# Inverting 16x16 blocks on two engines, and placing the inverse with ScalarE copies, in an 8-core linear-attention layer

## The chip, the cores and the metric

The kernel runs on the 8 cores of one Trainium2 chip. Every core runs the same program on its own share of the tokens, and no core waits for another. The metric is the device time in microseconds of the slowest core. The engines of a core are named as in the profile: PE is TensorE (PEld its weight loads), DVE is VectorE, ACT is ScalarE, POOL is GpSimd, SP is SyncE, which issues every DMA here.

## The reference

One layer: a layer norm, a gated delta rule (linear attention with 16 key heads and 32 value heads of 128), a small mixture-of-experts feed-forward network whose activated output gates the attention's, and a residual.

```python
x = L0_attn_hidden_states                      # 4 x 512 x 256
xn = _layernorm(x)
s = _L0_attn_ref(xn, ...)                      # below
g = _silu(_L0_ffn_ref(xn, ...))                # router, 8 experts of 176, a shared one of 704
return x + s * g

# _L0_attn_ref
mixed = hidden_states @ W_qkv                  # then a causal convolution of 4 taps, silu, split in q, k, v
z = (hidden_states @ W_z).reshape(B, T, NV, DV)
beta = jax.nn.sigmoid(hidden_states @ W_b)
g = -jnp.exp(A_log) * jax.nn.softplus(a + dt_bias)
q = _l2norm(q) * DK ** (-0.5)
k = _l2norm(k)
def step(S, xs):                               # over the tokens
    S = S * jnp.exp(gt)[..., None, None]
    kS = jnp.einsum('bhk,bhkv->bhv', kt, S)
    S = S + bt[..., None, None] * kt[..., :, None] * (vt - kS)[..., None, :]
    o = jnp.einsum('bhk,bhkv->bhv', qt, S)
var = jnp.mean(o * o, axis=-1, keepdims=True)
o = o * jax.lax.rsqrt(var + 1e-06) * norm_w * _silu(z)
return o.reshape(B, T, value_dim) @ W_out
```

## The kernel before

A core computes 256 tokens of one sequence, and runs the recurrence over 512 (four chunks of 128) to have the state. It handles 16 heads one after the other, each with two value heads, so a head has 8 units (2 value heads x 4 chunks). Everything is float32.

The recurrence is solved by chunk: with B the strictly triangular matrix of decayed and scaled key products of a unit (`bmat`, made by `b_of_head` from the key products and `decay_b`), the inverse of 1 - B is needed. It is built up from small blocks:

- `store_b`, `load_b`: `bmat` goes to DRAM and its 64 diagonal blocks of 16x16 come back, one per partition (`b16`).
- `mask_blocks`, `invert8` on DVE: the two 8x8 halves of each block are inverted by 13 small operations in a row.
- `invert16_w`, `invert16_x` (`product16`): two products of 8x8 matrices per block, each a multiplication to 64x512 elements and a sum over the last 8, give the corner of the 16x16 inverse `x16`.
- `store_x`, `load_x`: through DRAM again, to 32-column blocks `xq` spread over 128 partitions; `transpose_blocks` on DVE makes `xqT`.
- `merge_w`, `merge_x` on PE with `take_merge` on ACT and `merge` on DVE: from 16 to 32. `join_w`, `join_x`, `take_join`, `join`: from 32 to 64. `halves_w`, `halves_x`, `take_halves`, `halves`: from 64 to 128.
- `place`: the diagonal blocks are copied by six DMAs per head from `xq` and `xqT` into `inv` and `invT`, from which PE reads them in `halves_w` and `solve`.

Then per chunk i: `read_state`, `residual`, `solve`, `take_updates`, `add_to_state`, `new_state`; for the core's own two chunks also `query_state`, `attend`, `output`. The outputs are gated and scaled on POOL (`gate_outputs`, `output_norms`, `scale_outputs`), transposed (`gated_transpose`, `take_transposes`) and projected (`project_out`, summed by `add_out`). Ahead of all that stand `project` (four matrices a head: j is q, k, v, v), the taps of the convolution (`first_tap` on ACT, `taps` on DVE) and `silu`. The feed-forward network (`hidden`, `down`) fills gaps at the start and at the end.

The query norm before: ACT squares q by channel (`q_squares` writes into `conv`), PE sums over channels with a column of ones (`q_norm`, L556), DVE adds the epsilon (`q_square`, L1401), POOL takes the power.

Each engine works in its own fixed order. The order is written out as a loop over steps with one condition per function, `live(s - k)` meaning that head s - k is handled at this step:

```python
            for s in STEPS:
                if live(s - 2):
                    transpose_blocks(s - 2)
                if live(s - 3):
                    residual(s - 3, 2)
```

A function waits on semaphores for what it reads and for the buffers it writes. So an instruction whose input is late holds back all that stands behind it on its engine, and the SP queue likewise holds back all later DMAs.

Of the kernel before, what the change touches and what calls it, by code (L numbers as in the profile page):

```python
# [7 lines left out]
ALU = mybir.AluOpType  # L8
ACT = mybir.ActivationFunctionType
AX = mybir.AxisListType  # L10

P = 128
# [61 lines left out]
def layer_block(nc, dram, out):  # L74
# [9 lines left out]
    with ExitStack() as ctx:  # L84
# [3 lines left out]
        def sem(name):  # L88
# [79 lines left out]
        o_squares = sb("o_squares", [P, REP * P])  # L168
        k_squares = sb("k_squares", [P, NC_, P])
# [40 lines left out]
        zeroed, half_in, inv_in = (sem(s) for s in ("zeroed", "half_in", "inv_in"))  # L210
# [12 lines left out]
        tap_done, beta_done, qt_done, b_done, m_done, v_done, xq_done, xqT_done = (  # L223
            sem(s) for s in ("tap_done", "beta_done", "qt_done", "b_done", "m_done", "v_done", "xq_done", "xqT_done"))
# [9 lines left out]
        X16 = 2 + 2 * (R - 2) + 4  # L234
# [21 lines left out]
        def _(sp):  # L256
# [69 lines left out]
            def load_b(h):  # L326

                c = counts(h)
                if h:
                    sp.wait_ge(x16_done, c(X16) - X16 + 1)  # L330
# [17 lines left out]
            def load_x(h):  # L348

                c, before = counts(h), counts(h - 1)  # L350
                sp.wait_ge(half_in, before(64))
                sp.wait_ge(inv_in, before(32))
# [4 lines left out]
            def place(h):  # L357

                c, before = counts(h), counts(h - 1)
                if h == 0:  # L360
                    sp.wait_ge(zeroed, 4)
                sp.wait_ge(u_ps, before(4))
                sp.wait_ge(w64_ps, c(1))
                sp.wait_ge(half_in, c(64))
                sp.wait_ge(inv_in, c(32))
                sp.wait_ge(xqT_done, c(XT) + XT)
# [7 lines left out]
            for signal in (b_stored, b_in, x_stored, x_in16, half_in, inv_in):  # L374
                sp.sem_inc(signal, BASE)
            for s in STEPS:
                if live(s - 1) and s > 1:
                    load_b(s - 1)
                if live(s - 2):
                    place(s - 2)  # L380
                if s == -5:
                    first_loads()
# [1494 lines left out]
```

## Time and profile before

| | us |
|---|---|
| runs of the kernel before | 547.03, 549.86, 552.61 (median 549.86) |
| the profiled execution's own time | 544.95 |
| its span on the profiled core 4 | 542.9 |
| spans of the eight cores | 532.2 to 542.9 |
| mean granted TensorE clock of the cores | 0.967 to 0.990 |
| PE, DVE, ACT, POOL busy | 487.6, 433.6, 241.4, 181.9 |

The profile is of one execution. The span is from the first to the last instruction of the core; the execution's own time has some 2 us more around it. Busy times of matmuls contain the filling of the pipeline, so that PE at 96% of a stretch has hardly room.

### The profile page before, as it was taken

How to read it: one execution, taken by the hardware profiler on the slowest of the kernel's cores; microseconds unless marked ns; L12 is line 12 of the kernel's file. 1: busy time of each engine (PE TensorE's matmuls, PEld its weight loads, DVE VectorE, ACT ScalarE, POOL GpSimd, SP SyncE). 2: the span in 40 equal slices, each digit the busy share in tenths (PEclk: the TensorE clock that was granted, in tenths of full speed). 3: DMA queues.
4: the chain of work that ended last, by engine and by line, in shares of the span. 5: the costliest groups of instructions: out<-in, count | busy, mean ns of one | idle time of the engine just before them, and what ended most of it. 6: DMA issues, size and time to landing. Idle time of an engine off the chain costs nothing.

```text
span 542.9 us, 15837 instructions; the slowest of 8 cores (532.2 to 542.9 us)
## 1 busy us (share of the span) xinstructions
PE 487.6 (90%) x5836; PEld 379.2 (70%) x5836; DVE 433.6 (80%) x1025; ACT 241.4 (44%) x728; POOL 181.9 (34%) x249
## 2 busy tenths in 40 slices
PE   0989987879899999999989999999999999988896
PEld 0768755668686868686857777767776777777775
DVE  4637998486899999999997999999999999975331
ACT  0354333344363636363634454545454545452421
POOL 2001440312516161616141616161616161613302
PEclk9989997986999999999998999999999999999999
DMA  7722434731734443335333434334443431322200
GB/s 181 275 61 98 126 74 68 136 74 54 174 97 98 124 98 96 98 96 128 95 91 100 112 100 123 100 92 121 104 125 84 112 82 34 82 34 55 56 0 20
DMA packets 109094, 52.62 MB, mean 97 GB/s; under 512 B 78793, under 2 KB 99163, under 8 KB 108763
## 3 DMA queue, kind: packets, MB, share of 16 engines
q1 hardware_dynamic: 109019, 51.62, 38.0%
q8 instruction: 47, 0.77, 0.6%
q14 instruction: 28, 0.23, 0.2%
HBM read 38.55 MB, written 9.91 MB: 89 GB/s over the span
## 4 chain that ended last, share of the span: by engine, by line
PE 68%; DVE 12%; issue 6%; ACT 6%; DMA 5%; SPq 1%; POOL 0%; DVEq 0%; ACTq 0%; POOLq 0%
PE rps L545 15%; PE rps L720 6%; PE rps L749 5%; PE rps L683 5%; PE rps L663 4%; PE rps L506 4%; PE rps L701 3%; DVE conv L1377 3%; PE rps L518 3%; PE rps L648 3%; PE rps L655 3%; PE rps L692 3%; PE rps L711 2%; DMA x_units<-x 2%; DMA xq<-x_units 2%
## 5 line engine op out<-in xcount | busy, mean ns | idle before, releaser
L1377 DVE SCALAR_TENSOR_TENSOR conv<-rps,w_in,conv 128x509 f32<-128x509 f32 (+2 forms) x192 | 130.3, 678 | 4.6
L545 PE MATMUL rps<-xnT,w_in 128*128 128x512 f32 (+1 forms) x256 | 113.8, 569 | 7.8 <-ACT gatedT L1110 7.3
L1768 POOL TENSOR_TENSOR gated<-o,z 128x512 f32<-128x512 f32 x16 | 30.2, 1884 | 187.3 <-DVE o L1537 187.3
L545 PEld LDWEIGHTS rps<-xnT,w_in 128*128 128x128 f32 x256 | 48.8, 201 | 37.5 <-issue 34.5
L1710 POOL TENSOR_TENSOR decay_b<-decay,beta_k 128x512 f32<-128x512 f32 x32 | 32.6, 1040 | 92.4 <-DVE beta_k L1391 51.5
L1078 ACT ACTIVATE upd<-rps 128x256 f32<-128x256 f32 x64 | 24.7, 386 | 68.0 <-PE rps L683 68.0
L1720 POOL TENSOR_TENSOR kw<-k_tok,wsuf_b 128x512 f32<-128x512 f32 x32 | 35.8, 1137 | 45.3 <-PE rps L701 45.3
L994 ACT ACTIVATE conv<-rps,w_in 128x512 f32<-128x512 f32 x64 | 40.2, 628 | 5.3 <-PE rps L545 5.3
L1511 DVE SCALAR_TENSOR_TENSOR resid<-rps,prep,v 128x128 f32<-128x128 f32 x96 | 28.5, 338 | 12.8 <-PE rps L663 12.7
L683 PEld LDWEIGHTS rps<-resid,inv 128*128 128x128 f32 x192 | 29.6, 197 | 11.3 <-DVE resid L1511 7.8
L1409 DVE TENSOR_TENSOR_SCAN decay<-step_rows,starts 128x1024 f32<-128x1024 f32 x16 | 36.9, 2309 | 0.0
L720 PE MATMUL rps<-w_z,xnT 128*128 128x256 f32 x128 | 36.8, 411 | 0.0
L1040 ACT ACTIVATE wq<-rps 128x256 f32<-128x256 f32 x16 | 6.2, 385 | 67.3 <-PE rps L612 67.3
L701 PE MATMUL rps<-upd,kw 128*128 128x128 f32 x192 | 31.1, 285 | 4.7 <-ACT upd L1078 4.7
L663 PE MATMUL rps<-state,qkT 128*128 128x256 f32 x96 | 31.5, 409 | 3.9 <-DVE state L1523 2.5
L683 PE MATMUL rps<-resid,inv 128*128 128x128 f32 x192 | 30.5, 283 | 1.5 <-DVE resid L1511 1.5
L749 PE MATMUL rps<-w_out,gatedT 128*128 128x256 f32 x128 | 31.7, 390 | 0.0
L701 PEld LDWEIGHTS rps<-upd,kw 128*128 128x128 f32 x192 | 25.6, 194 | 8.4 <-issue 8.3
L1523 DVE SCALAR_TENSOR_TENSOR state<-state,prep,rps 128x128 f32<-128x128 f32 x64 | 18.9, 337 | 15.7 <-PE rps L701 15.6
L1046 ACT ACTIVATE wq<-rps 128x256 f32<-128x256 f32 x16 | 6.2, 385 | 50.7 <-PE rps L629 50.7
L749 PEld LDWEIGHTS rps<-w_out,gatedT 128*128 128x128 f32 x128 | 23.2, 189 | 3.2
L648 PEld LDWEIGHTS rps<-invT,bmat 64*64 64x64 f32 x256 | 17.1, 142 | 10.0 <-issue 7.5
(177 smaller groups left out, 1106.2 us busy)
## 6 DMA issues: line engine op xcount, KB each, us to landing
w_in<-in_w_in SPq DMA_DIRECT2D x16, 520.0 KB, 4.1
step_rows<-g_rows SPq DMA_DIRECT2D x16, 512.0 KB, 5.0
b_units<-bmat SPq DMA_DIRECT2D x16, 512.0 KB, 3.2
w_z<-in_w_z SPq DMA_DIRECT2D x16, 256.0 KB, 2.9
w_out<-in_w_out SPq DMA_DIRECT2D x16, 256.0 KB, 3.3
xq<-x_units SPq DMA_DIRECT2D x16, 128.0 KB, 2.9
inv<-xq SPq DMA_DIRECT2D x64, 32.0 KB, 2.1
wd<-in_ffn_down SPq DMA_DIRECT2D x5, 384.0 KB, 4.0
```

Source lines behind the costliest of these rows:

```text
L545: done = nc.tensor.matmul(ps[PROJ_BANK[j]][:, 0:T - t0], w_in[h % 2][:, k * 4 * P + j * P:k * 4 * P + (j + 1) * P], xnT[:, k, t0:T], start ...
L648: done = nc.tensor.matmul(ps[TRI][H:P, u * H:(u + 1) * H], bmat[h % 2][0:H, u, H:P], invT[0:H, u, :], start=True, stop=True)
L663: nc.tensor.matmul(ps[SCAN][:, 0:REP * P], qkT[h % 3][:, 1, i * C:(i + 1) * C], state[:, :], start=True, stop=True).then_inc(ks_ps, 1)
L683: done = nc.tensor.matmul(ps[SCAN][:, g * P:(g + 1) * P], inv[h % 2][:, g * NC_ + i, :], rhs, start=True, stop=True)
L701: done = nc.tensor.matmul(ps[SCAN][:, (REP + g) * P:(REP + g + 1) * P], kw[h % 2][:, g * NC_ + i, :], upd[:, g * P:(g + 1) * P], start=Tru ...
L720: done = nc.tensor.matmul(ps[Z_BANK][:, i * D:(i + 1) * D], xnT[:, k, T0 + i * C:T0 + (i + 1) * C], w_z[h % 2][:, k, :], start=(k == 0), s ...
L749: done = nc.tensor.matmul(ps[OUT_BANK][:, i * D:(i + 1) * D], gatedT[:, g, i * C:(i + 1) * C], w_out[h % 2][:, g, :], start=(g == 0), stop ...
L994: nc.scalar.activation(conv[:, j, span(j)], src, ACT.Copy, scale=w_in[h % 2][:, TAPS + j * KC + KC - 1:TAPS + (j + 1) * KC]).then_inc(conv ...
L1377: nc.vector.scalar_tensor_tensor(dst, src, w_in[h % 2][:, k:k + 1], dst, ALU.mult, ALU.add).then_inc(tap_done, 1)
L1409: nc.vector.tensor_tensor_scan(decay[h % 2][:, :, :].rearrange("p u t -> p (u t)"), step_rows[:, :], starts[:, :], 0.0, ALU.mult, ALU.add) ...
L1710: nc.gpsimd.tensor_tensor(decay_b[:, us, :], decay[h % 2][:, us, :], beta_k2[:, us].unsqueeze(2).to_broadcast([P, NC_, C]), ALU.mult).then ...
L1720: nc.gpsimd.tensor_tensor(kw[h % 2][:, us, :], k_tok[:, :, :], wsuf_b[:, us].unsqueeze(2).to_broadcast([P, NC_, P]), ALU.mult).then_inc(kw ...
```

## The change

Four things, and a new order on every engine.

1. `product16` moves from DVE to POOL. The sum over 8 elements is no longer one reduction but three additions, of 4 and 4, 2 and 2, and 1 and 1 columns. `invert8` stays on DVE and counts on a semaphore of its own (`x8_done`).
2. `place` is no longer six DMAs but six ACT copies, counted by `place_done`.
3. The query norm: PE transposes q (four instructions for two chunks), ACT squares from PSUM with a sum along the row, POOL adds the epsilon. `q_square` on DVE goes.
4. The loops over steps of all five engines are written in another order.

```diff
-                for rows in BLOCKS[:2]:
-                    sp.dma_start(invT[rows, :, rows], xqT[h % 2][rows, :, :]).then_inc(half_in, 16)
-                for rows in BLOCKS[2:]:
-                    sp.dma_start(inv[h % 2][rows, :, rows], xq[h % 2][rows, :, :]).then_inc(half_in, 16)
-                for rows in BLOCKS[:2]:
-                    sp.dma_start(inv[h % 2][rows, :, rows], xq[h % 2][rows, :, :]).then_inc(inv_in, 16)
...
+            def place(h):
+
+                c, before, to = counts(h), counts(h - 1), inv[h % 2]
+                if h == 0:
+                    act.wait_ge(zeroed, 4)
+                act.wait_ge(u_ps, before(4))
+                act.wait_ge(w64_ps, c(1))
+                act.wait_ge(xqT_done, c(XT) + XT)
+                for rows in BLOCKS[:2]:
+                    nc.scalar.activation(invT[rows, :, rows], xqT[h % 2][rows, :, :], ACT.Copy).then_inc(place_done, 1)
+                for rows in BLOCKS[2:] + BLOCKS[:2]:
+                    nc.scalar.activation(to[rows, :, rows], xq[h % 2][rows, :, :], ACT.Copy).then_inc(place_done, 1)
...
-                for i in range(C0, NC_):
-                    at = NORM + i - C0
-                    done = nc.tensor.matmul(ps[PROJ_BANK[0]][:, at:at + 1], conv[:, 0, i * C:(i + 1) * C], cst[:, ONES:ONES + 1],
-                                            start=True, stop=True)
+                pe.wait_ge(mixed_done, c(4) + 2)
+                for i in range(NO):
+                    done = nc.tensor.transpose(ps[PROJ_BANK[0]][:, i * C:(i + 1) * C], qkT[h % 3][:, 0, (C0 + i) * C:(C0 + i + 1) * C], ident)
...
-                nc.scalar.activation(conv[:, 0, span(0)], qkT[h % 3][:, 0, span(0)], ACT.Square).then_inc(sq_done, 1)
+                for i in range(NO):
+                    done = nc.scalar.activation(q_square_out[:, i, :], ps[PROJ_BANK[0]][:, i * C:(i + 1) * C], ACT.Square, accum_out=q_sq[:, i:i + 1])
...
-                nc.vector.tensor_tensor(p16[:, :, :, :], left.unsqueeze(2).to_broadcast([N16, R, R, R]),
-                                        right.rearrange("p k j -> p j k").unsqueeze(1).to_broadcast([N16, R, R, R]), ALU.mult).then_inc(x16_done, 1)
-                n += 1
-                dve.wait_ge(x16_done, c(X16) + n)
-                nc.vector.tensor_reduce(to, p16[:, :, :, :], AX.X, ALU.add).then_inc(x16_done, 1)
...
+                pool.wait_ge(x8_done, c(X8) + X8)
+                pool.wait_ge(x16_done, c(X16) + n)
+                nc.gpsimd.tensor_tensor(p16[:, :, :, :], left.unsqueeze(2).to_broadcast([N16, R, R, R]),
+                                        right.rearrange("p k j -> p j k").unsqueeze(1).to_broadcast([N16, R, R, R]), ALU.mult).then_inc(x16_done, 1)
+                for m in (4, 2):
+                    n += 1
+                    pool.wait_ge(x16_done, c(X16) + n)
+                    nc.gpsimd.tensor_tensor(p16[:, :, :, 0:m], p16[:, :, :, 0:m], p16[:, :, :, m:2 * m], ALU.add).then_inc(x16_done, 1)
+                n += 1
+                pool.wait_ge(x16_done, c(X16) + n)
+                nc.gpsimd.tensor_tensor(to, p16[:, :, :, 0], p16[:, :, :, 1], ALU.add).then_inc(x16_done, 1)
```

The first place is POOL, where a head of the middle of the run is handled. kw is `weighted_k`, decay_b the decays that `b_of_head` needs, gated `gate_outputs` and `scale_outputs`, o_t to o_r the output norms. Before:

```order
L1720 TENSOR_TENSOR kw<-k_tok,wsuf_b 128x512 x2
L1768 TENSOR_TENSOR gated<-o,z 128x512
L1754 TENSOR_TENSOR o_t<-o_sq,q_mean 128x4
L1756 TENSOR_TENSOR o_t<-o_t,eps 128x4
L1758 TENSOR_TENSOR o_n<-o_t,mhalf 128x4
L1760 TENSOR_TENSOR o_r<-o_n,q_scale 128x4
L1710 TENSOR_TENSOR decay_b<-decay,beta_k 128x512 x2
L1732 TENSOR_TENSOR k_norm<-k_t,half 128x4
L1776 TENSOR_TENSOR gated<-gated,o_r 128x512
```

After, POOL again from the weighted keys on; p, w and x on these rows are the products of the 16x16 inverse:

```order
L1683 TENSOR_TENSOR kw<-k_tok,wsuf_b 128x512 x2
L1722 TENSOR_TENSOR k_norm<-k_t,half 128x4
L1702 TENSOR_TENSOR p<-x,bn 64x512
L1707 TENSOR_TENSOR p<-p 64x64x4
L1707 TENSOR_TENSOR p<-p 64x64x2
L1710 TENSOR_TENSOR w<-p 64x64
L1702 TENSOR_TENSOR p<-w,x 64x512
L1707 TENSOR_TENSOR p<-p 64x64x4
L1707 TENSOR_TENSOR p<-p 64x64x2
L1710 TENSOR_TENSOR x<-p 64x8x8
L1760 TENSOR_TENSOR gated<-o,z 128x512
L1673 TENSOR_TENSOR decay_b<-decay,beta_k 128x512 x2
```

The eight operations of the products stand between the key norms and the gating of an older head, and ahead of the next head's decay_b.

The second place is PE from the first merge product to the state update of chunk 2, in the middle of the run. xqT,bmat with x32 is `merge_w`, xq,wq is `merge_x`, xqT,bmat with x16 is `join_w`, w_z the gate's projection, cst,gated the transposes of the gated outputs, upd,kw `add_to_state`. Before:

```order
L612 MATMUL rps<-xqT,bmat 32x32 x32
L720 MATMUL rps<-w_z,xnT 128x256 x2
L683 MATMUL rps<-resid,inv 128x128 x2
L620 MATMUL rps<-xq,wq 32x32 x32
L739 MATMUL rps<-cst,gated 128x128 x4
L701 MATMUL rps<-upd,kw 128x128 x2
L545 MATMUL rps<-xnT,w_in 128x512 x2
L711 MATMUL rps<-upd,scores 128x128 x2
L629 MATMUL rps<-xqT,bmat 32x32 x16
```

After, PE over the same stretch:

```order
L591 MATMUL rps<-xqT,bmat 32x32 x32
L698 MATMUL rps<-w_z,xnT 128x256 x2
L599 MATMUL rps<-xq,wq 32x32 x32
L642 MATMUL rps<-state,qkT 128x256
L698 MATMUL rps<-w_z,xnT 128x256 x2
L608 MATMUL rps<-xqT,bmat 32x32 x16
L661 MATMUL rps<-resid,inv 128x128 x2
L670 MATMUL rps<-state,qkT 128x256
L717 MATMUL rps<-cst,gated 128x128 x4
L679 MATMUL rps<-upd,kw 128x128 x2
```

The join products now follow the merge products within this stretch and stand ahead of the solve of chunk 2 and of the gated transposes; the small `join_x` products and an attend product come behind the state update, and only then the projection that stood right behind it before.

The third place is ACT around the copies of the join products, where the placement has been put. rps into invT and inv is `join`, wh is `take_halves`. After:

```order
L1094 ACTIVATE z<-rps 128x512
L1056 ACTIVATE invT<-rps 32x8x32
L1056 ACTIVATE inv<-rps 32x8x32 x2
L1043 ACTIVATE invT<-xqT 32x8x32 x2
L1045 ACTIVATE inv<-xq 32x8x32 x4
L969 ACTIVATE conv<-rps,w_in 128x512
L1031 ACTIVATE wh<-rps 64x512
```

Before, the same place on ACT had the squares of the outputs and the gate between the join copies and the half products:

```order
L1064 ACTIVATE invT<-rps 32x8x32
L1064 ACTIVATE inv<-rps 32x8x32 x2
L1095 ACTIVATE o_squares,o_sq<-o 128x128 x2
L1102 ACTIVATE z<-rps 128x512
L1052 ACTIVATE wh<-rps 64x512
```

The placement has taken the stead of the squares, and the next head's first tap (conv) now stands between it and the copy of the half products.

## Rows read from the trace of the kernel before

**Rows 1.** The page: busy time by engine, and the chain that ended last.

```profile
PE 487.6 (90%) x5836; PEld 379.2 (70%) x5836; DVE 433.6 (80%) x1025; ACT 241.4 (44%) x728; POOL 181.9 (34%) x249
PE 68%; DVE 12%; issue 6%; ACT 6%; DMA 5%; SPq 1%; POOL 0%; DVEq 0%; ACTq 0%; POOLq 0%
```

**Rows 2.** Busy time by stretch; last three: granted clock, DMA share, GB/s.

```profile
67.27:97.06 29.79, 24.87 (x309) 17.40 (x308) 24.97 (x51) 10.94 (x29) 6.25 (x9) 0.83 0.39 69
...
215.27:242.37 27.10, 26.06 (x352) 20.23 (x351) 25.04 (x59) 13.82 (x44) 11.09 (x16) 1.00 0.38 97
269.46:300.40 30.94, 27.72 (x353) 20.87 (x351) 26.31 (x60) 13.93 (x44) 10.83 (x16) 0.94 0.33 85
```

**Rows 3.** Waits from 67 to 161 us: us in total, times, longest.

```profile
PE rps L612 <- DVE xqT L1444: 5.9, 3, 2.7
DVE xqT L1444 <- DMA xq<-x_units: 5.6, 2, 2.9
...
PE rps L648 <- ACT inv L1064: 2.0, 1, 2.0
PE rps L648 <- DMA inv<-xq: 1.9, 1, 1.9
```

**Rows 4.** Timeline of PE: start, us, instruction, idle before it.

```profile
223.99 0.75 PE L612 MATMUL rps<-xqT,bmat 32*32 32x32 f32 x64
...
227.35 0.61 PE L701 MATMUL rps<-upd,kw 128*128 128x128 f32 x4
228.57 1.96 PE L545 MATMUL rps<-xnT,w_in 128*128 128x512 f32 x4 [0.61 <-ACT gatedT L1110]
...
283.45 0.26 PE L620 MATMUL rps<-xq,wq 32*32 32x32 f32 x8 [1.75 <-issue]
...
285.23 1.19 PE L545 MATMUL rps<-xnT,w_in 128*128 128x512 f32 x1 [0.44 <-ACT gatedT L1110]
```

**Rows 5.** DVE: products by line (ns min/median/max), and the halves' timeline.

```profile
L1493 DVE TENSOR_TENSOR p<-w,x x16: 1003/1018/1033, 69.0 to 490.5; 64x512 f32<-64x512 f32 x16
L1497 DVE TENSOR_REDUCE w<-p x16: 677/678/679, 67.8 to 488.2; 64x64 f32<-64x512 f32 x16
...
233.72 0.27 DVE L1478 TENSOR_TENSOR x<-bn,cst 64x128 f32<-64x128 f32 x1
...
236.28 0.18 DVE L1486 TENSOR_TENSOR x<-x,t 64x12 f32<-64x12 f32 x1
```

**Rows 6.** POOL by line, DVE's scan, and one meeting of POOL and DVE.

```profile
L1768 POOL TENSOR_TENSOR gated<-o,z x16: 1301/1926/1946, 127.5 to 529.5; 128x512 f32<-128x512 f32 x16
L1710 POOL TENSOR_TENSOR decay_b<-decay,beta_k x32: 1040/1041/1043, 51.9 to 469.7; 128x512 f32<-128x512 f32 x32
L1756 POOL TENSOR_TENSOR o_t<-o_t,eps x16: 200/200/202, 131.0 to 531.0; 128x4 f32<-128x4 f32 x16
L1409 DVE TENSOR_TENSOR_SCAN decay<-step_rows,starts x16: 2279/2281/2608, 48.9 to 448.3; 128x1024 f32<-128x1024 f32 x16
...
268.27 1.02 DVE L1493 TENSOR_TENSOR p<-w,x 64x512 f32<-64x512 f32 x1
268.51 1.95 POOL L1768 TENSOR_TENSOR gated<-o,z 128x512 f32<-128x512 f32 x1 [11.08 <-DVE o L1537]
```

**Rows 7.** DMA of the 16x16 inverses: issues, and the page's time to landing.

```profile
270.08 0.85 SPq L345 DMA_DIRECT2D x_units<-x  x2
...
272.71 0.38 SPq L355 DMA_DIRECT2D xq<-x_units  x1
...
xq<-x_units SPq DMA_DIRECT2D x16, 128.0 KB, 2.9
```

**Rows 8.** ACT by line: copies of the join products, squares of k.

```profile
L1064 ACT ACTIVATE inv<-rps x32: 373/374/376, 85.8 to 507.1; 32x256 f32<-32x256 f32 x32
L1026 ACT ACTIVATE k_squares<-rps x64: 267/278/288, 46.5 to 466.0; 128x128 f32<-128x128 f32 x64
```

**Rows 9.** PE by line: a transposition of 128x128.

```profile
L739 PE MATMUL rps<-cst,gated x64: 272/273/329, 145.5 to 534.2; 128*128 128x128 f32 x64
```

More of the change, by code:

```diff
@@ L846, in _ @@
                 if live(s - 2):
+                    read_state(s - 2, 1)
+                if live(s) and s > 0:
+                    q_norm(s)
+                if s == -1:
+                    hidden(10)
+                if live(s - 1):
+                    v_by_token(s - 1, 1)
+                if live(s) and s > 0:
+                    k_products(s)
+                if s == 2:
+                    solve(0, 1)
+                if s == 17:
+                    down(0, 2)
+                if s == -2:
+                    decay_sums()
@@ L913, in _ @@
[L913 to L922 removed]
+                    hidden(8)
+                if live(s - 1):
+                    join_w(s - 1)
         @block.scalar
@@ L1551, in _ @@
             for s in STEPS:
+                if s == -4:
+                    normalise()
                 if live(s - 2):
                     transpose_blocks(s - 2)
+                if s == 1:
+                    b_of_head(0, 1)
+                if s == -3:
+                    softplus()
+                if s == -5:
+                    constants_set()
+                if s == -3:
+                    hidden_product(0)
+                if live(s - 1):
+                    taps(s - 1, 2)
+                if s == -3:
+                    hidden_product(1)
@@ new lines, in _ @@
+                if live(s - 3) and s > 3:
+                    new_state(s - 3, 1)
+                if s == 3:
+                    new_state(0, 1)
+                if s == 17:
+                    routed_hidden(3)
+                if live(s - 2):
+                    scaled_v(s - 2, 1)
+                if s == -4:
+                    take_small()
+                if s == -2:
+                    hidden_product(2)
+                if s == 18:
+                    routed_hidden(5)
+                if live(s - 2):
+                    merge(s - 2)
@@ L1606, in _ @@
+                if live(s) and s > 0:
+                    decays(s)
                 if live(s - 3):
@@ L1636, in _ @@
+                if live(s) and s > 0:
+                    k_beta(s)
+                if s == -1:
+                    taps(0, 0)
                 if s == 0:
                     hidden_product(10)
+                if s == -5:
+                    units_set()
+                if s == 1:
+                    hidden_product(15)
+                if live(s - 2):
+                    residual(s - 2, 1)
+                if live(s - 1):
+                    scaled_v(s - 1, 0)
+                if live(s):
+                    b_of_head(s, 0)
```

865 lines of the change are left out of this document (392 added, 473 removed).

## The prediction

> **What bounds the kernel now.** Read the shares first [rows 1]: TensorE is busy 487.6 us of a span of 542.9, VectorE 433.6, and of the chain of work that ended last 68% lies on TensorE and 12% on VectorE. Averages hide the stages, so cut the span by head [rows 2]. In the middle of the run a head takes 27.10 us in an undisturbed stretch; there TensorE is busy 26.06 at full clock and VectorE 25.04, while ScalarE has 13.82 and GpSimd 11.09. So two engines are nearly full: TensorE sets the pace, VectorE is 1 us behind it, and the 1.04 us that TensorE idles per head are small waits, mostly one of 0.61 for ScalarE's copy of the gated transposes [rows 4]. An early stretch of one head is slower, 29.79 us, with TensorE at a granted clock of 0.83 and busy for only 24.87 [rows 2]. There TensorE waits for transposed blocks that wait for the DMA that reads the 16x16 inverses back (5.9 us), and twice for the placed inverse (1.9 and 2.0; the second named after a ScalarE copy, but the six placement DMAs were issued until just before) [rows 3]. A disturbed head in the middle shows what a stall costs: TensorE stood 1.75 us, then one wide matmul took 1.19 us at the lower of its two clock levels (1.2 against 2.4 GHz), and the head took 30.94 instead of 27.10 [rows 2, 4].
>
> **VectorE's part.** It loses per head two products and two reductions, 2 x 1018 + 2 x 678 ns = 3.4 us [rows 5], and one tiny addition of the query norm, 0.2 at most. Its 25.04 us become 21.5. On its own this shortens nothing, because TensorE has 26.06. What it buys is freedom: residuals, states and taps are ready earlier than TensorE asks, so the waits of 1.04 us per head can go. I take 26.1 for the new undisturbed head: 26.06 plus 0.1 for the queries' norm (four transposes of 0.27 us [rows 9] in the place of four one-column matmuls; 0 if both kinds cost the same, 1.1 if the old ones were free) less the share of 26.06 that is only the filling of the pipeline after a wait. The orders back this: the transposes of the gated outputs are now followed by the state update, the small merge products and an attend product, some 1.6 us, before the projection into the same bank; before, 0.5 us of work stood there and 0.61 of wait [rows 4]. 303 us of the run, 11.2 heads, are of this kind: 11.2 x 1.0 = **11 us off**. Bounds: 0.2 us a head if new small waits eat the rest (2 us), and 1.5 a head (17 us) if the waits' filling goes too.
>
> **GpSimd's part.** It gains per head two products of 64x512, each followed by additions of 256, 128 and 64 elements. No such operation of GpSimd is in the trace. The nearest: gated<-o,z with two full inputs of 512 elements took 1.30 us when alone and 1.93 typically; decay_b with a repeated input 1.04; a four-element addition 0.20 [rows 6]. So a product is 1.3 if it is like the first, and 1.95 if the 64-byte steps of its right input slow it as they slow VectorE, where it takes 1.02 us against 0.68 for a reduction of as many elements [rows 5]. The additions, by a line from 0.20 to 1.30, are 0.75, 0.5 and 0.35; with four gaps of 0.08, one inversion half is 3.2 to 3.9 us (4.3 with strided additions), both 6.4 to 8.6; I take **7.2**. GpSimd goes from 11.09 to 18.5 us a head: no bound by its sum.
>
> Its latency is what counts. The path of one head runs from the end of the 8x8 halves through the products, the store, the load, the block transposes to the first merge product on TensorE. By the new orders TensorE has from the state update (which frees VectorE for the halves) to that merge product one head less the ten pieces between merge and update: 26.1 less 4.0 (start of the merge to the end of the update, 223.99 to 227.96) less about 2.6 (join product, half a gate projection, two reads of the state) [rows 4] = 19.5 us. Of this the halves take 0.7 + 2.7 [rows 5], and block transposes and semaphores 0.5; store, load and landing take 2.6 + 2.9 = 5.6 [rows 7]. That leaves **10 us for the products against 7.2**. To the 7.2 comes blocking: gated<-o,z began at 268.51 while a VectorE product with two SBUF inputs ran from 268.27 to 269.3, and took 1.95 instead of 1.30 [rows 6]; VectorE's scan, 2.28 us with two SBUF inputs, once 2.61 [rows 6], now falls among the products. The Trainium skill (SBUF — State Buffer, Who interferes with whom) has the rule: such a VectorE instruction and a GpSimd instruction that reads SBUF exclude each other, and the second waits whole. The row agrees. If the products wait for the scan the 7.2 become 9.5, still under 10; at the upper end 8.6 + 2.3 = 10.9, 0.9 late, and the head costs 27.0, as before. Cost taken: 0; bound 0.9 x 11 = 10 us.
>
> Queued behind the products on GpSimd are the gating of an older head and the next decay_b, for which VectorE's b_of_head waits. Decay_b is asked for some 14 us after the state update (the halves, three taps, the scan, the queries' taps, scores and the small key sums stand ahead of it on VectorE); the products end at 3.4 + 7.2 to 3.4 + 9.5, so at 10.6 to 13, and the gating adds 1.3. That just fits, up to 0.3 us late, where VectorE has 4 us of slack a head.
>
> **ScalarE's part.** Six placement copies of 32x256 at 374 ns like the join's copies [rows 8], 2.25 us a head, and two squares of 278 ns [rows 8] with their sums instead of one square, 0.5 more. 13.82 becomes 16.6 of 26: hidden by sum. By place: they stand behind the join copies and ahead of the next head's first tap and of the copy of the half products. TensorE needs four of them at its half products, and between the join products and those stand an attend product, a 512-column projection, a read and an output projection, 4.8 us; three join copies and four placements take 7 x 0.375 + 0.3 = 2.9. If that cover were gone the cost would be 2.3 us a head. The first tap is 1.3 us later than TensorE's projection, and VectorE waits then for the output projection anyway.
>
> **DMA.** Six placements leave SyncE's queue, about 4 us of issue per head. The stores and loads of the 16x16 blocks come through sooner. In the front 3.9 us of waits for placements go, some of the 5.9 for the read-back stays, and the low clock behind these stalls (0.83 of 29.79 us alone is 5 us) partly goes [rows 2, 3]. The late routing loads are spread over later heads. I take **4 us off** for the front, bounds 0 and 10. The tail, from 464 us, alternates latency and the remaining output products of the feed-forward part; its last head has the longer products but no placement DMAs: 0, bounds -3 and +3.
>
> **The sum** against the profiled execution's own 544.95 us: 11 + 4 = 15 off, 530. That execution lay 0.9% under the median of the runs, 549.86; against the median, **535 us**.
>
> **The rivals.**
> (a) The pace was TensorE's and stays: the waits of 1.04 us come back elsewhere in the new orders, the stalls of the front with them. For it: TensorE was 96% busy already. Time 546 to 552.
> (b) Slower: the products on GpSimd outlast their 10 us. Each microsecond beyond goes straight into the head, since block transposes stand first in VectorE's round and TensorE waits at the merge product. At 12 us (both kinds of operation 1.6 times my values) the head is 28.1, and 11 heads of +1.0 give 11 us; but TensorE then stands about 2 us in each head, as in the disturbed head, whose lowered clock cost 2.1 beyond its stall of 1.75. With that 28.1 turns into 29 to 30: +20 to +30, less the front's 4: some 570. It decides from 10 us on, and as a gain is lost at 11. Against: the 1.30 of gated<-o,z. The Trainium skill (GPSIMD Engine Reference, Engine selection) speaks against the change in general: elementwise work with two inputs is about twice as slow on GpSimd as on VectorE, so use VectorE. By it a product is 2.04 us, and the two halves come to 8.8 us, under 10: the engine's slowness alone doesn't reach this rival.
> (c) The front gains more: all its stalls at full clock, and 1.5 us a head in the middle: 17 + 10 = 27 off, 523.
> (d) The change doesn't relieve VectorE, since its waits for GpSimd grow as its work shrinks: the head stays at 27. This is (a) in time.
>
> **How the numbers follow.** Forecast (528 to 543) 0.57; (c) 0.14; (a) and (d) 0.15; (b) 0.14. The range from 521 to 552 leaves out (b) and the edge of (c). A measurement of this kernel can tell about 1% from no change: faster than 544.4 is 0.57 + 0.14 and a little of (a), 0.72; within 1% 0.13; slower 0.15.
>
> **What the profile after would show.** An undisturbed head of 26.1 us with TensorE busy 26, VectorE 21.5, GpSimd near 18.5, ScalarE 16.5. A product on GpSimd of 1.3 to 1.95 us, both halves 6.4 to 8.6. No wait of VectorE's transposes for the read-back in the middle of the run; if there is one, (b) has begun. No wait of TensorE's half products for placements. A mean granted clock above 0.97. The forecast is wrong if heads in the middle take 27 us or more although VectorE is busy under 22: then latency, not load, was what the removed work stood in.

## The result, and the profile after

The changed kernel takes **536.46 us** (median of 4 runs, 532.52 to 545.95), the kernel before, run beside it, 551.24 (median of 4). The ratio is 0.9734, with a 95% interval from 0.9677 to 0.9791: 2.7% off, where 535 us was forecast. Run again later it gave 0.9827 [0.9757, 0.9897], so the gain is 1.7 to 2.7%, and the two intervals together span 1.0 to 3.2%.

The profiled execution of the changed kernel is the slowest of its four (545.95 us, with core 3 at 544.2), and the ratios leave such slow executions out while the medians hold them, so that the two don't always stand in the same order. The rows below are of core 4 (524.7 us), beside core 4 of before (542.9). That core was one of the two slowest before and is one of the three fastest after, so its difference flatters the change; the mean of the eight cores fell by 7.9 us, from 539.2 to 531.3. Page of the kernel after, core 4: busy time of PE and DVE, and the chain that ended last, by engine.

```profile
PE 471.2 (90%) x5804; PEld 367.7 (70%) x5804; DVE 408.5 (78%) x945; ACT 293.6 (56%) x874; POOL 292.5 (56%) x393
PE 35%; DVE 24%; issue 13%; DMA 12%; POOL 11%; ACT 3%; SPq 1%; DVEq 1%; POOLq 0%; ACTq 0%
```

The chain has changed its nature. Before, 68% of it lay on TensorE [rows 1]; now 35% does, and GpSimd, whose share was 0%, has 11%, VectorE 24%, DMA 12%. The kernel is shorter and at the same time less plainly bound by one engine. Now cut the span at the first matmul of each head's 259-column projection: four heads of the front, then eleven. Windows of the kernel before, core 4 (us, then busy time of PE, PEld, DVE, ACT and POOL, granted clock, DMA share, GB/s):

```profile
31.41:158.34 126.93, 109.86 (x1124) 83.23 (x1122) 96.36 (x214) 51.28 (x149) 31.53 (x42) 0.91 0.43 103
158.34:461.84 303.50, 288.69 (x3853) 223.08 (x3852) 278.52 (x642) 152.20 (x473) 122.09 (x165) 0.99 0.39 99
```

The same of the kernel after, core 4, and below them one undisturbed head and a disturbed one:

```profile
28.42:149.62 121.20, 103.84 (x1116) 78.60 (x1115) 88.91 (x195) 60.31 (x174) 56.65 (x75) 0.93 0.45 103
149.62:444.64 295.02, 282.17 (x3831) 219.89 (x3829) 264.05 (x586) 188.24 (x573) 200.04 (x265) 0.99 0.38 95
...
364.10:389.52 25.42, 25.19 (x350) 19.75 (x349) 23.76 (x54) 17.10 (x53) 18.08 (x25) 1.00 0.36 96
201.56:230.92 29.36, 26.96 (x351) 20.83 (x349) 24.14 (x54) 17.11 (x53) 18.09 (x25) 0.94 0.34 83
```

The whole difference of this core, 542.9 - 524.7 = 18.2 us, is 3.0 ahead of the first head, 5.7 in the front four, 8.5 in the eleven after them and 1.0 in the tail. The undisturbed head fell from 27.10 [rows 2] to 25.42, by 1.7 us; but over eleven heads only 8.5 / 11 = 0.8 a head is left. So there are two things to explain: a head that is better than forecast (26.1), and a mean head that gives half of it back. VectorE is busy 23.76 a head, not 21.5, and that too wants a reason.

Why the head is short shows around the gated transposes. TensorE's timeline in the kernel after, core 4:

```profile
327.08 0.60 PE L717 MATMUL rps<-cst,gated 128*128 128x128 f32 x4
327.52 0.62 PE L679 MATMUL rps<-upd,kw 128*128 128x128 f32 x4
...
328.71 0.71 PE L689 MATMUL rps<-upd,scores 128*128 128x128 f32 x4
329.25 1.88 PE L527 MATMUL rps<-xnT,w_in 128*128 128x512 f32 x4
```

Between the transposes and the projection into their bank now lie 1.6 us of other matmuls, and the projection has no idle time ahead of it; before it had 0.61 us in each such head [rows 4].

What gives time back shows in the waits. Those of the whole kernel after, core 4 (us, times, longest):

```profile
POOL kw L1683 <- PE rps L679: 69.4, 14, 14.8
DVE xqT L1431 <- DMA xq<-x_units: 13.3, 9, 3.0
PE rps L591 <- DVE xqT L1431: 9.5, 6, 2.7
PE rps L599 <- issue: 6.2, 3, 2.2
```

VectorE's block transposes wait for the read-back of the 16x16 inverses 9 times (2 before), TensorE behind them 6 times, for 9.5 us (on this core before: 4 times, 6.5 us). But most of that stands in the front (6.4 of the 9.5). In the eleven heads alone, core 4, the longest of TensorE's waits are these; kernel after first, kernel before below:

```profile
PE rps L599 <- issue: 6.2, 3, 2.2
PE rps L579 <- DVE o L1509: 3.6, 11, 1.0
PE rps L591 <- DVE xqT L1431: 1.5, 2, 0.8
...
PE rps L545 <- ACT gatedT L1110: 6.6, 11, 0.7
PE rps L701 <- ACT upd L1078: 2.3, 11, 0.2
PE rps L620 <- issue: 1.8, 1, 1.8
```

So on this core the time is given back mainly in two ways. TensorE stalls three times inside the second merge product, without a releaser that the profile shows, where it did so once before; two of the three heads with such a stall take 29.3 us. And it waits once a head for VectorE's output (`o`), which stands right behind the scan in VectorE's order. The read-back is the third and smallest part here; on cores 3 and 5 it is as large as the stalls (6.2 us). Of the waits for the placed inverse two of 0.4 us are left, in the tail.

### The profile page after: what moved, and what is told of

It reads as the page before. It is cut to its first block, busy times and chain, and to the rows that moved or that the text cites. A ratio compares the mean times of both kernels' runs of the same rounds, so it can differ in the third digit from the quotient of the medians.

```text
span 544.2 us, 15887 instructions; the slowest of 8 cores (522.6 to 544.2 us)
## 1 busy us (share of the span) xinstructions
PE 482.9 (89%) x5804; PEld 375.7 (69%) x5804; DVE 404.3 (74%) x945; ACT 293.4 (54%) x874; POOL 290.5 (53%) x393
## 4 chain that ended last, share of the span: by engine, by line
PE 38%; DMA 18%; DVE 17%; POOL 12%; issue 11%; ACT 2%; SPq 2%; DVEq 0%; POOLq 0%; ACTq 0%
PE rps L527 7%; DMA xq<-x_units 6%; POOL p L1707 5%; POOL p L1702 5%; PE rps L698 5%; DVE t L1471 4%; DMA step_rows<-g_rows 3%; DVE conv L1370 3%; DMA x_units<-x 3%; PE rps L661 3%; DMA b<-b_units 2%; PE rps L642 2%; DVE x L1474 2%; PE rps L500 2%; DMA b_units<-bmat 2%
## 5 line engine op out<-in xcount | busy, mean ns | idle before, releaser
L527 PEld LDWEIGHTS rps<-xnT,w_in 128*128 128x128 f32 x256 | 46.7, 201 | 26.6 <-issue 24.9
L1707 POOL TENSOR_TENSOR p<-p 64x256 f32<-64x256 f32 x64 | 56.8, 888 | 5.0
L1396 DVE TENSOR_TENSOR_SCAN decay<-step_rows,starts 128x1024 f32<-128x1024 f32 x16 | 45.9, 2868 | 4.8 <-DMA step_rows<-g_rows 4.8
L1702 POOL TENSOR_TENSOR p<-x,bn 64x512 f32<-64x512 f32 x16 | 24.1, 1505 | 42.1 <-DVE x L1474 42.1
L698 PE MATMUL rps<-w_z,xnT 128*128 128x256 f32 x128 | 39.7, 439 | 0.0
L1760 POOL TENSOR_TENSOR gated<-o,z 128x512 f32<-128x512 f32 x16 | 20.3, 1266 | 31.2 <-DVE o L1509 31.2
L642 PEld LDWEIGHTS rps<-state,qkT 128*128 128x128 f32 x96 | 17.4, 199 | 20.9 <-issue 10.3
L1019 ACT ACTIVATE wq<-rps 128x256 f32<-128x256 f32 x16 | 6.1, 384 | 45.9 <-PE rps L591 45.9
L661 PEld LDWEIGHTS rps<-resid,inv 128*128 128x128 f32 x192 | 27.5, 197 | 4.2 <-issue 1.6
L698 PEld LDWEIGHTS rps<-w_z,xnT 128*128 128x128 f32 x128 | 25.6, 212 | 4.0
```

The source lines that it names most:

```text
L527: done = nc.tensor.matmul(ps[PROJ_BANK[j]][:, 0:T - t0], w_in[h % 2][:, k * 4 * P + j * P:k * 4 * P + (j + 1) * P], xnT[:, k, t0:T], start ...
L642: nc.tensor.matmul(ps[SCAN][:, 0:REP * P], qkT[h % 3][:, 1, i * C:(i + 1) * C], state[:, :], start=True, stop=True).then_inc(ks_ps, 1)
L661: done = nc.tensor.matmul(ps[SCAN][:, g * P:(g + 1) * P], inv[h % 2][:, g * NC_ + i, :], rhs, start=True, stop=True)
L698: done = nc.tensor.matmul(ps[Z_BANK][:, i * D:(i + 1) * D], xnT[:, k, T0 + i * C:T0 + (i + 1) * C], w_z[h % 2][:, k, :], start=(k == 0), s ...
L1396: nc.vector.tensor_tensor_scan(decay[h % 2][:, :, :].rearrange("p u t -> p (u t)"), step_rows[:, :], starts[:, :], 0.0, ALU.mult, ALU.add) ...
L1702: nc.gpsimd.tensor_tensor(p16[:, :, :, :], left.unsqueeze(2).to_broadcast([N16, R, R, R]), right.rearrange("p k j -> p j k").unsqueeze(1). ...
```

## VectorE and GpSimd hold each other up

Why VectorE is busier than forecast shows in its timeline. VectorE from the 8x8 halves to the scan, kernel after, core 4:

```profile
355.92 0.61 DVE L1466 TENSOR_TENSOR x<-bn,cst 64x128 f32<-64x128 f32 x1
356.56 0.89 DVE L1471 TENSOR_TENSOR t<-x,bn 64x12 f32<-64x12 f32 x1
...
359.55 0.17 DVE L1474 TENSOR_TENSOR x<-x,t 64x12 f32<-64x12 f32 x1
...
363.41 3.36 DVE L1396 TENSOR_TENSOR_SCAN decay<-step_rows,starts 128x1024 f32<-128x1024 f32 x1
```

GpSimd in the same stretch:

```profile
355.34 2.09 POOL L1683 TENSOR_TENSOR kw<-k_tok,wsuf_b 128x512 f32<-128x512 f32 x2 [3.85 <-PE rps L679]
...
359.81 1.52 POOL L1702 TENSOR_TENSOR p<-x,bn 64x512 f32<-64x512 f32 x1 [1.41 <-DVE x L1474]
361.40 1.19 POOL L1707 TENSOR_TENSOR p<-p 64x256 f32<-64x256 f32 x2
362.68 0.29 POOL L1710 TENSOR_TENSOR w<-p 64x64 f32<-64x64 f32 x1
363.11 1.51 POOL L1702 TENSOR_TENSOR p<-w,x 64x512 f32<-64x512 f32 x1
364.70 2.59 POOL L1707 TENSOR_TENSOR p<-p 64x256 f32<-64x256 f32 x1
```

Read the two against each other. Left alone a product takes 1.5, the first two additions behind it 1.19 together (0.80 for the first), the last 0.29. The scan begins at 363.41, 0.30 after the second product has begun, and takes 3.36 instead of 2.28 [rows 6]: it stands until the product ends at 364.62 and then runs. The addition at 364.70 stands until the scan ends at 366.77. And the first operations of the halves (0.27 for the first before [rows 5], 0.61 now; 0.89 for a 64x12 product whose neighbours take 0.17) stand behind GpSimd's weighted keys, which wait for the state update (3.85) and so begin with the halves. In this head: scan +1.08, halves +1.05 (from 355.92 to 359.72, 3.80 for 2.75), so 2.1 of the 2.3 us by which VectorE is busier than forecast; the scan's median over the 16 heads of this core is 3.36. The Trainium skill (SBUF — State Buffer, Who interferes with whom) says that the two engines share a pair of SBUF ports as an exclusive lock. The traces agree, here for operations as small as 64x12: an instruction that stood ends within 0.3 us of the other's end plus its own time alone (the scan at 366.77 against 364.62 + 2.28; GpSimd's spans are rough).

## The experiments

Each kernel ran beside the kernel before, and ratios are to that; the medians are of different groups of runs, in which the kernel before had 551.24, 552.16, 552.19 and 553.84, so kernels are compared by their ratios. The key number is the undisturbed head: the shortest distance that recurs between the first matmuls of two heads' 259-column projections, on cores 0 and 4.

| kernel | undisturbed head, us | median, us | ratio, 95% |
|---|---|---|---|
| before | 27.09 | 551.24 | 1 |
| old orders, products on GpSimd | 26.96 | 554.25 | 1.0002 [0.9955, 1.0048] |
| old orders, placement on ScalarE | 27.09 | 550.55 | 0.9966 [0.9928, 1.0004] |
| old orders, both | 26.96 | 548.45 | 0.9931 [0.9894, 0.9968] |
| old orders, all three edits | 26.96 | 551.01 | 0.9929 [0.9878, 0.998] |
| new orders, products on VectorE | 27.62 | 559.85 | 1.0121 [1.0082, 1.016] |
| new orders, placement by DMA | 25.42 | 552.65 | no interval |
| after | 25.42 | 536.46 | 0.9734 [0.9677, 0.9791] |
| after, third buffer of weighted keys | 24.93 | 532.85 | 0.9671 [0.96, 0.9741] |
| after, scan ahead of the new state | 26.13 | 547.23 | 0.993 [0.9892, 0.9969] |
| both of these | 25.95 | 539.32 | 0.9791 [0.9712, 0.987] |
| third buffer, scan behind the state | 25.91 | 543.32 | 0.9817 [0.975, 0.9884] |

**One part undone in the new orders.** The products back on VectorE:

```diff
-    nc.gpsimd.tensor_tensor(p16, left..., right..., ALU.mult)   # and three additions, twice
+    nc.vector.tensor_tensor(p16, left..., right..., ALU.mult)
+    nc.vector.tensor_reduce(to, p16, ...)                       # twice
```

> The changed kernel with its new orders, but the two products of the 16x16 inverse back on VectorE (multiplication and reduction as before): the first ahead of the addition of the output projection, the second behind the taps of k. Theory 1, the relief of VectorE is what pays: VectorE is back at 25.0 us of work a head, a head takes 27 us or more, the kernel about 547 us. Theory 2, the new orders pay and the products could be anywhere: heads stay near 25.5 to 26 us, and since the path through the products is about 4 us shorter (3.4 us plus what stands between, against 8.3) the waits for the read-back of the 16x16 inverses vanish: 525 to 530 us.

559.85 us, 1.2% slower than the kernel before, and slower than either theory said. Window of an undisturbed head of it, core 4:

```profile
318.12:345.74 27.62, 25.37 (x350) 19.77 (x349) 26.31 (x58) 17.11 (x53) 10.80 (x16) 1.00 0.38 88
```

And the longest of TensorE's waits on that core:

```profile
PE rps L579 <- DVE o L1526: 20.4, 12, 1.8
```

VectorE is busy 26.31 of 27.62 us and TensorE, busy 25.37 (25.19 in the kernel after), waits 1.7 us in each of twelve heads for VectorE's outputs. In the new orders VectorE's load sets the pace; the relief is what makes them usable. About 1.2 of the 26.31 us is again standing behind GpSimd's weighted keys (in this head the masking of the blocks took 1.25 us for 0.41 and the first operation of the halves 0.60 for 0.27). I chose the products' places, and the second stands right ahead of the scan and the output that TensorE waits for, so a part of the loss may be this place's.

One part of theory 2 came true: with the products on VectorE the waits of its transposes for the read-back are all but gone, 0.5 to 1.3 us by core against 7.1 to 22.0 in the kernel after. So those waits are the price of the products' longer path on GpSimd.

The placement back on SyncE's queue, behind the load of the 16x16 blocks (a place I chose, so some of its cost may be this place's):

```diff
-    nc.scalar.activation(inv[rows, :, rows], xq[rows, :, :], ACT.Copy)   # six of these
+    sp.dma_start(inv[rows, :, rows], xq[rows, :, :])
```

> The changed kernel with its new orders, but the inverse placed by six DMAs a head on SyncE's queue, right behind the loads of the 16x16 blocks; ScalarE loses its six copies. If the placement DMAs cost what the prediction gave them, the front loses 4 us and TensorE waits for placements again at the half products: about 541 us. If they were hidden by the new orders: 536 us, as the changed kernel. If they delay the stores and loads of the 16x16 inverses in SyncE's queue, more waits for the read-back in the middle heads: 545 us.

552.65 us, level with the kernel before (552.16 beside it) and worse than any of the three forecasts, though its undisturbed head is 25.42, the same as after: TensorE's pace doesn't ask for the ScalarE copies. What goes wrong stands in the timeline of SyncE's queue, core 0:

```profile
164.96 1.25 SPq L370 DMA_DIRECT2D invT<-xqT  x2
166.25 1.26 SPq L372 DMA_DIRECT2D inv<-xq  x2
167.56 1.28 SPq L374 DMA_DIRECT2D inv<-xq  x2
168.93 2.39 SPq L289 DMA_DIRECT2D wg<-comb_rows  x3
171.37 0.43 SPq L300 DMA_DIRECT2D step_rows<-g_rows  x1
```

And in VectorE's timeline, core 0:

```profile
186.24 2.29 DVE L1401 TENSOR_TENSOR_SCAN decay<-step_rows,starts 128x1024 f32<-128x1024 f32 x1 [10.27 <-DMA step_rows<-g_rows]
```

Six placements take the queue for 4 us in front of the row load that the scan needs: it was issued 20.3 us into this head, against 14.9 in the same head of the kernel after, core 4. Beside gather loads it also took 14.8 us to land (12.4 at most in the kernel after; medians 5.9 and 4.8), and the scan stood 10.27 us. This wait came to 14.9 us in 3 heads of this core, against 3.8 in 2 on core 0 of the kernel after. Of the 18.6 us by which core 0 is longer it explains at most 11; the rest is not traced to one cause. Moving the placement keeps other loads on time; it doesn't shorten a step of its own.

**One part done alone in the old orders.** The products only, then the placement only:

```diff
+    weighted_k(s, 1); invert16_w(s); invert16_x(s)     # GpSimd's order
-    invert16_w(s - 1) ... invert16_x(s - 1)            # VectorE's order
```

> The kernel before with its old orders, and only the two products moved to GpSimd, behind the weighted keys. Theory 1, the relief of VectorE pays by itself: an undisturbed head falls from 27.09 to 26.1 to 26.5 us, 540 us in all. Theory 2, the orders pay: TensorE keeps its waits (0.61 for the copy of the gated transposes, which is TensorE's and ScalarE's order alone), the head stays at 27.0, and only the longer path of the products shows, in waits for the read-back: 549 to 555 us.

```diff
+    place(s - 1)          # ScalarE's order, ahead of take_join(s - 1)
-    place(s - 2)          # SyncE's order
```

> The kernel before with its old orders, and only the placement moved from six DMAs a head to six ScalarE copies, ahead of the copy of the join products. If the placement DMAs cost the front 3.9 us of waits and clock behind them: 546 us, and no wait of the half products for a placement. If that time is given back at the next wait for the read-back: 550 us, no change. A middle head stays at 27.09 in either case, ScalarE having 13 us free.

Ratios of 1.0002 and 0.9966: nothing. The second run also corrects a reading of the prediction. Of the 3.9 us of waits at the half products it gave to placements, the 2.0 us named after a ScalarE copy stay with the placement on ScalarE. TensorE's waits there and at the first merge product in this run, core 4, front:

```profile
PE rps L592 <- DVE xqT L1437: 10.7, 3, 5.5
PE rps L628 <- ACT inv L1056: 2.0, 1, 2.0
```

L1056 is the join copy, L1064 before. In both kernels it follows on ScalarE right behind a silu, with the placement long under way or done, and TensorE waits the same 2.0 us for it [rows 3]. So only the 1.9 was a placement. Together, and then with the query norm as the third edit:

> The kernel before in its old order, with both moves made at once: the 16x16 products on GpSimd behind weighted_k, and the placement by six ScalarE copies ahead of the join's. Only the orders and the query norm stay as before. Theory 1 (TensorE's small waits are set by its own order, the moves only make the new orders possible): the middle head stays at 27.0 to 27.1 us with its 0.6 us wait for gatedT, and the whole is 546 to 552, ratio 0.995 to 1.0. Rival (the two moves are enough together, since the transfers come through sooner and VectorE is free): heads of about 26.3, whole 538 to 543, ratio 0.98 to 0.985.

```diff
-    nc.tensor.matmul(norm column, conv[:, 0, ...], ones)      # ScalarE squares first, VectorE adds eps
+    nc.tensor.transpose(bank, qkT[...], ident)                # ScalarE squares with a sum, GpSimd adds eps
```

> All three edits (products on GpSimd, placement on ScalarE, the query norm from transposes), in the orders of before. If the edits need the new orders (theory 1): 545 to 549, ratio 0.988 to 0.995, heads near 27. Rival (the query norm is what opens the heads, since the wait for gatedT and for the norm's sum are its neighbours): 536 to 540, ratio near 0.975.

0.9931 and 0.9929. The two moves together give 0.7%, the query norm nothing that shows, and the other 1 to 2% need the new orders. Window of an undisturbed head with all three edits in the old orders, core 0:

```profile
320.48:347.45 26.97, 25.58 (x351) 19.82 (x349) 21.73 (x53) 16.71 (x52) 16.10 (x24) 1.00 0.40 105
```

And, from TensorE's timeline of that head, the three rows with idle time ahead of them:

```profile
322.61 0.68 PE L679 MATMUL rps<-upd,kw 128*128 128x128 f32 x4 [0.21 <-ACT upd L1070]
328.94 0.70 PE L642 MATMUL rps<-state,qkT 128*128 128x256 f32 x2 [0.58 <-DVE state L1495]
336.29 1.95 PE L527 MATMUL rps<-xnT,w_in 128*128 128x512 f32 x4 [0.60 <-ACT gatedT L1102]
```

VectorE has 5 us of slack there and TensorE still idles 1.4, because what it waits for follows too closely on what it has just done. Relieving VectorE doesn't touch such a wait; another order does.

**What is left in the kernel after.** I thought that it was the path of the inverse, and tried its two collisions.

```diff
-        kw = [sb(f"kw{k}", [P, U, P]) for k in range(2)]
+        kw = [sb(f"kw{k}", [P, U, P]) for k in range(3)]      # and the wait for the state update one head older
```

To make room, the copied half products share the buffer of invT, and two small routing buffers that of the squares; nothing else is changed.

> The kernel after with a third buffer for the weighted keys, so that GpSimd doesn't wait for the state update of the older head before it forms them; they then run before the 8x8 inversion begins on VectorE. Theory 2 (what is left in the heads is the path 8x8 halves, products, store, load, block transposes; in it the halves lose about 1 us a head to GpSimd's weighted keys): first operations of the halves back from 0.61 and 0.89 to 0.27 and 0.16, the wait of VectorE's transposes for the read-back falls by 1 us in each head that has it, whole 531 to 534, ratio to the kernel before 0.963 to 0.969. Rival (the landing of the read-back is set by the DMA queue's other traffic): halves shorter but the same waits, 535 to 538, ratio 0.972 to 0.977.

532.85 us, 0.9671. As its interval touches that of after, both were run again side by side:

> The kernel with the third buffer for the weighted keys again, beside the kernel after on the same chip. If the buffer is worth something, its median is 2 to 5 us under that of the kernel after in the same call; if the first result (0.9671 against 0.9734, with intervals that touch) was chance, within 1 us.

> The kernel after, unchanged, as the measure for its neighbours: 534 to 538, ratio 0.97 to 0.978.

0.964 [0.9543, 0.9737] against 0.9827 [0.9757, 0.9897]: the third buffer beats both kernels, and by the two pairs of ratios it is 0.6 to 1.9% under the kernel after, which itself came out above its expected 534 to 538. By the medians, on which the expectation was put, the buffer would be chance (544.34 against 545.17); the ratio rests on two executions of it and four of the kernel after (lowest times 529.87 and 539.85). What decides is the profiles, two of each kernel: the eleven heads take 290.3 and 292.6 us with the buffer and 298.0 and 298.9 without, as means of the eight cores. Window of an undisturbed head, core 0:

```profile
356.30:381.23 24.93, 24.93 (x351) 19.68 (x349) 22.03 (x54) 16.99 (x53) 17.99 (x25) 1.00 0.38 98
```

VectorE's timeline there, the halves' first two operations and the scan:

```profile
373.04 0.28 DVE L1466 TENSOR_TENSOR x<-bn,cst 64x128 f32<-64x128 f32 x1
373.35 0.16 DVE L1471 TENSOR_TENSOR t<-x,bn 64x12 f32<-64x12 f32 x1
...
380.40 2.43 DVE L1396 TENSOR_TENSOR_SCAN decay<-step_rows,starts 128x1024 f32<-128x1024 f32 x1
```

And GpSimd's:

```profile
369.51 2.04 POOL L1683 TENSOR_TENSOR kw<-k_tok,wsuf_b 128x512 f32<-128x512 f32 x2
```

The keys run 3.5 us ahead of the halves and collide with nothing; VectorE is at 22.03, and TensorE is busy 24.93 of 24.93 us, its floor. The halves are back at 2.7 us. But the waits for the read-back did not fall by 1 us a head as I expected: 9.5 us on core 0 and 16.7 on core 4 (7.1 and 13.3 in the kernel after); that part of the theory fell. The gain is the half microsecond of the head. It goes through the scan: with the halves back in time the scan and the output behind it come sooner, and TensorE's wait for that output, 11 times on core 0 in the kernel after, is left once:

```profile
PE rps L579 <- DVE o L1509: 5.3, 11, 1.1
...
PE rps L579 <- DVE o L1509: 2.1, 1, 2.1
```

The scan out of the products' way, first alone, then with the buffer:

```diff
-    decays(s)                 # the scan, ahead of output(s - 3, 1)
+    decays(s)                 # ahead of new_state(s - 2, 0)
```

> The kernel after with VectorE's scan of the decays moved behind the second output of the older head and the first tap, to just ahead of the first new state, where GpSimd's products are over. Theory 2: products and their additions no longer meet the scan, both halves of the inverse 8.3 to about 6.5 us, scan 3.36 back to 2.28, the read-back lands 1.5 us sooner: whole 529 to 533, ratio 0.96 to 0.967. Rival (the decay's path to b_of_head through GpSimd's decay_b is as tight): VectorE waits for decay_b about 2 us a head, whole 540 or more, ratio from 0.98 on.

> Third buffer for the weighted keys and the moved scan together, in the kernel after. Theory 2: the gains add, heads of 25.4 with no wait for the read-back from the fifth on, whole 526 to 530, ratio 0.953 to 0.962. Rival of either run above: no better than the worse of the two.

547.23 and 539.32, both worse than without it, and neither theory had it right. GpSimd's additions are down to 598 ns on average (951 on core 0 of the kernel after), VectorE's wait for decay_b is small, and with buffer and scan together the waits for the read-back fall to 3.2 to 4.9 us on every core (7.1 to 22.0 after): the meeting of scan and products was a cause of them. The waits of the run with the scan alone moved, core 0, name what was pushed:

```profile
PE rps L642 <- DVE state L1499: 14.0, 14, 1.8
```

1.0 us in each of 14 heads: the new state, which TensorE reads next, now stood behind the scan. In the kernel after this wait is 0.8 us in all on core 0. So the scan was put behind the state:

```diff
     new_state(s - 2, 0)
+    decays(s)
```

> Kernel after with the third buffer for the weighted keys, and VectorE's scan right behind the new state instead of ahead of it. The run with the scan ahead of the state was slower: TensorE then waited 14 times for that state, 14.0 us in sum on core 0. If that wait alone spoiled it, it is gone here, the products still miss the scan (additions of 600 ns instead of 920), and the whole is 526 to 531, ratio 0.955 to 0.964. Rival 1: the 2.3 us only move on, to the scores and beta times k, so that VectorE waits for decay_b and TensorE for the scores: 535 to 542, ratio 0.972 to 0.985. Rival 2: the path through the products had already stopped mattering with the third buffer: 531 to 534, equal to that kernel.

Its waits, core 0:

```profile
PE rps L661 <- DVE resid L1483: 8.9, 15, 1.2
```

543.32, ratio 0.9817, rival 1 by the ratio but not by its reason. The 2.3 us moved on again, not to decay_b (4.5 us in 15 heads, 4.6 in 10 with the buffer alone) but to the residuals, 0.6 us a head, and VectorE's own wait for ScalarE's first taps grew to 19.4 us in 17 (6.3 in 3 in the kernel after). Where the scan stands in the kernel after it costs 1.1 us of blocking, of which TensorE feels 0.2 us in an undisturbed head at the output behind it; in both other places the undisturbed head is 0.7 to 1.0 us longer.

## Why the prediction was right, and where it was not

The forecast of 535 us is within 1.5 of the time, and its main reason holds: VectorE's relief by itself shortens next to nothing (the old orders show it, 26.96 against 27.09), and lets most of TensorE's small waits of 1.04 us be ordered away (0.23 is left). But that the sum came out so close is partly luck. The head fell 0.7 us further than forecast and waits and stalls gave as much and more back, two misses that cancel; and the profiled executions support less than the sum. By stage, us taken off:

| stage | forecast | core 4 | core 0 | mean of eight cores |
|---|---|---|---|---|
| ahead of the first head | 0 | 3.0 | 1.8 | 1.9 |
| front, four heads | 4 | 5.7 | 4.6 | 1.2 |
| middle, eleven heads | 11 | 8.5 | 12.2 | 5.3 |
| tail | 0 | 1.0 | -0.6 | -0.4 |
| sum | 15 | 18.2 | 18.0 | 7.9 |

The second profiled execution of the kernel after has a mean of 7.7 off. The measured ratios are of the slowest core of each execution, and they hold 9.6 to 14.7 us; which core is slowest, and by how much, is not explained.

- **The middle head, 26.1: missed, it is 25.42.** I took TensorE's 26.06 us of busy time as its floor, with 0.5 more as a bound. With the third buffer 24.93 was seen. TensorE's busy time here holds the filling behind every short wait: a head counts 26.06 before, 25.93 with both moves in the old orders, 25.58 with the new query norm there, 25.19 after and 24.93 without idle time, the last three with the same matmuls. The query norm took off 0.2 to 0.35 (four one-column matmuls of 0.58 us in all became two transposes of 0.38) where I had 0.1 added, having counted four transposes; in the old orders even that moved no time (26.96 with it and without).
- **"No wait of VectorE's transposes for the read-back in the middle": missed.** They wait 5 to 12 times, TensorE 4 to 17 us by core over the whole run and up to 6.2 in the middle. Rival (b) is there in small. Both halves of the product took about 8.3 us, within my 7.2 to 9.5, but the allowance of 10 was too wide: the 8x8 halves came 1.1 late and the head is 0.7 shorter, which leaves about 8.2. From the products' end to transposes that waited it took 5.2 to 6.3 us in the middle of core 4, where I had 5.6, so such a wait is 0.3 to 1.3 us long. A stall of TensorE that nothing in the profile explains costs more there (in the disturbed head above 2.2 us inside the second merge product, clock 0.94, head 29.36; before had the same kind [rows 2, 4]).
- **The middle in sum: forecast 11, measured 8.5** on core 4, 12.2 on core 0 (eleven heads of 27.68 against 26.57), 5.3 as the mean of the eight. Eleven undisturbed heads would give 18; three stalls instead of one, the waits for the output behind the scan and the read-back take the rest.
- **VectorE's 21.5: missed, 23.8**, by the blocking. The 21.5 itself was right: 21.73 in the old orders, 22.03 with the third buffer. I had let GpSimd wait for VectorE and not VectorE for GpSimd, and had not seen the weighted keys meet the halves.
- **GpSimd's 18.5 and ScalarE's 16.6: right**, 18.08 and 17.10; a placement copy took 410 ns, not 374. A product took 1.50, between my 1.3 and 1.95. The Trainium skill (GPSIMD Engine Reference, Engine selection) makes two-input elementwise work about twice as slow on GpSimd; for this product the trace has 1.50 against 1.02 on VectorE [rows 5], 1.5 times as long.
- **The front, 4 off: measured 5.7** on core 4 and 4.6 on core 0 in four heads, but 1.2 as the mean of the eight cores, and 1.8 to 3.0 ahead of them that I had not counted. The reason was off: only 1.9 of the 3.9 us was a wait for a placement, and the placement moved alone gave 0.3%, no measurable change. On core 4 the wait for the read-back took its place in that run (10.7 us in the front for 5.9), on core 0 it did not (3.0 for 6.9), so what sets the front stays open. The clock did not rise above 0.97 as forecast: 0.951 to 0.976 after, 0.967 to 0.990 before.
- **The tail, 0: right**, 1.0 less on core 4, 0.6 more on core 0.

Open is what starts the stalls at the merge products ("issue", 3.5 to 6.6 us by core after, 2.6 to 4.9 before), and how much of the gain depends on their number in a run. The query norm alone, without the two moves, wasn't tried, nor were the new orders with none of the edits.

## What to carry to other kernels

Edits that are worth nothing one by one were worth 0.7% together and 1.7 to 2.7% with an order that uses them: price the order, not the instruction that was moved. When work goes to GpSimd, lay its timeline over VectorE's and look for every pair that meets, in both directions. The busy time of a matmul engine that idles in small pieces is no floor; here that of the same matmuls shrank from 25.58 to 24.93 us a head as the pieces went. And read a change on all cores before pricing its stages: the two cores that I read gave 18 us, the mean of the eight 8.

## What the hardware showed that I had not expected

VectorE and GpSimd wait for each other's whole instruction in these traces, even where one is tiny: a 64x12 product took 0.89 us instead of 0.17 beside GpSimd's keys, a scan 3.36 instead of 2.28, GpSimd's addition of 64x256 2.59 instead of 0.8. Such a wait shows in the profile as longer busy time, not as idle time. A third buffer, which did nothing but let GpSimd start earlier, took 0.5 us off the undisturbed head.
